# Attention denominators in four column tiles, and their inverses repeated by GpSimd before TensorE transposes them

## The edit

The denominators of each 128-feature block now go to their own 32 partitions of the PSUM bank (each of a block's four heads eight times), in four matmuls that each start and stop. All 128 partitions are copied and transposed by four full transposes, VectorE inverts one of each eight equal columns, and the second turn and the split are gone. GpSimd copies each head's inverse 32 times (`spread_heads`), and TensorE transposes these blocks, four transposes a block, into the layout of `q_T`. GpSimd's new work stands after the affine step of tile 1 in the first group and of tile 0 in the second and third. TensorE's loop over the second and third group is written out.

```diff
+    HR = 32
+    REP = HR * C // NH
...
-        z_hl = sb("z_hl", [NH, 2, GR], F32R)
+        z_rep = sb("z_rep", [P, C, TPG, P])
...
+            def spread_heads(c):
+
+                wait(pool, z_ok, c)
+                wait(pool, zb_done, c * 4 - 4)
+                pool.tensor_tensor(cols[:], eps_col[:, 0:2], eps_col[:, 0:2], ALU.add)
+                for u in range(C):
+                    heads = z_row[:, :, u * 4:u * 4 + 4].unsqueeze(3).broadcast_to([P, TPG, 4, HR])
+                    pool.tensor_copy(z_rep[:, u].rearrange("p t (h r) -> p t h r", r=HR), heads).then_inc(zrep_ok, 1)
...
                 c0 = pool.snap(b * NG + 1)
+                spread_heads(c0)
                 for i in range(TPG):
                     q_low(i, c0, 0)
                 for i in range(3):
                     affine(i, c0)
+                    if i == 1:
+                        spread_heads(c0 + 1)
...
                     for i in range(3):
                         q_low(i + 1, c, g)
                         affine(i, c)
+                        if i == 0:
+                            spread_heads(c + 1)
...
-                copy(den_sb, den_ps[0:NH, :]).then_inc(den_ok, 1)
-
-            def z_hi(c):
-                wait(act, zt_ps, c)
-                wait(act, zb_done, c * 4 - 4)
-                copy(z_hl[:, 0, :], den_ps[0:NH, :]).then_inc(zhi_ok, 1)
+                copy(den_sb, den_ps[:]).then_inc(den_ok, 1)
...
-                wait(dve, zt_ps, c - 1)
-                dve.reciprocal(z_row[:, :, 0:NH], zrow_ps[:, 0:TPG * NH].rearrange("p (t h) -> p t h", h=NH)).then_inc(z_ok, 1)
-
-            def z_low(c):
-                wait(dve, zhi_ok, c)
-                dve.tensor_tensor(z_hl[:, 1, :], den_ps[0:NH, :], z_hl[:, 0, :], ALU.subtract).then_inc(zlo_ok, 1)
+                wait(dve, zb_done, c * 4 - 4)
+                one_of_each = zrow_ps[:].rearrange("p (t h r) -> p t h r", h=NH, r=REP)[:, :, :, 0]
+                dve.reciprocal(z_row, one_of_each).then_inc(z_ok, 1)
...
-                    mm = pe.matmul(den_ps[0:NH, :], ksum_h[:, u, :], q_T[:, u, bass.ds(g * GR, GR)], start=(u == 0), stop=(u == C - 1))
+                    mm = pe.matmul(den_ps[u * HR:(u + 1) * HR, :], ksum_h[:, u, :], q_T[:, u, bass.ds(g * GR, GR)], start=True, stop=True)
...
                 wait(pe, den_ok, c)
-                pe.matmul(zrow_ps[:, 0:NH], ident, ones[:, 0:NH], start=True, stop=True)
                 for t in range(TPG):
-                    mm = pe.transpose(zrow_ps[:, t * NH:(t + 1) * NH], den_sb[:, t * P:(t + 1) * P], ident[0:NH, 0:NH])
+                    mm = pe.transpose(zrow_ps[:, t * P:(t + 1) * P], den_sb[:, t * P:(t + 1) * P], ident)
                 mm.then_inc(dt_ps, 1)
 
-            def turn_back(c):
-                wait(pe, z_ok, c)
-                for t in range(TPG):
-                    mm = pe.transpose(den_ps[:, t * P:(t + 1) * P], z_row[:, t, :], ident)
-                mm.then_inc(zt_ps, 1)
-
             def spread_z(u, c):
 
-                wait(pe, zlo_ok, c)
+                wait(pe, zrep_ok, ticks(u, c))
                 if u >= 2:
                     wait(pe, qp_ok, ticks(u - 2, c))
-                pe.matmul(zb_ps[u % 2][:], spread[:, u, :], z_hl[:, 0, :], start=True, stop=False)
-                pe.matmul(zb_ps[u % 2][:], spread[:, u, :], z_hl[:, 1, :], start=False, stop=True).then_inc(zb_done, 1)
+                for t in range(TPG):
+                    mm = pe.transpose(zb_ps[u % 2][:, t * P:(t + 1) * P], z_rep[:, u, t, :], ident)
+                mm.then_inc(zb_done, 1)
...
-                with pe.Fori(1, NG - 1) as g:
+                for g in range(1, NG - 1):
                     phase2(pe.snap(b * NG + g + 1), g, True, True)
```

More of the change, by code:

```diff
@@ L68, in wait_apart, with build @@
     eng.wait_ge(sem, value + 1)
-def build(nc, x, wq, wk, wv, wd, bq, bk, bv, bd, gamma, beta, wr, wi, fbias, dft, dft_mid, consts, spread_f, out):
+def build(nc, x, wq, wk, wv, wd, bq, bk, bv, bd, gamma, beta, wr, wi, fbias, dft, dft_mid, consts, out):
     ROWS, D = x.shape
@@ L106, in build @@
         kv_T = sb("kv_T", [P, C, P])
-        ksum_h = sb("ksum_h", [P, C, NH])
-        z_hl = sb("z_hl", [NH, 2, GR], F32R)
+        ksum_h = sb("ksum_h", [P, C, HR])
+        z_rep = sb("z_rep", [P, C, TPG, P])
         gamma_bc = sb("gamma_bc", [P, D])
@@ L113, in build @@
         bias_rows = sb("bias_rows", [P, D], F32R)
-        cst = sb("cst", [P, 3 * P + C * NH])
+        cst = sb("cst", [P, 3 * P + C * HR])
         ident, head_mask, ones = cst[:, 0:P], cst[:, P:2 * P], cst[:, 2 * P:3 * P]
-        own_head = cst[:, 3 * P:].rearrange("p (u h) -> p u h", h=NH)
-        spread = sb("spread", [NH, C, P], F32R)
+        own_head = cst[:, 3 * P:].rearrange("p (u h) -> p u h", h=HR)
         pick = sb("pick", [P, 2, P], F32R)
@@ L147, in build @@
         junk = work[:, 5, :]
-        den_sb = work[0:NH, 6, :]
-        z_row = work[:, 4, :].rearrange("p (t n) -> p t n", t=TPG)
+        den_sb = work[:, 6, :]
+        z_row = work[:, 4, 0:TPG * NH].rearrange("p (t h) -> p t h", h=NH)
         kx_T = work[:, 0:4, :]
@@ L181, in build @@
         by_sp = out_st = sems("out_st")
[L182 to L185, removed]
+        by_pool = made_by("kacc_zero kacc_ok gam_ok gb_ok qlo_ok zrep_ok") + sems("x1lo_ok")
+        kacc_zero, kacc_ok, gam_ok, gb_ok, qlo_ok, zrep_ok = by_pool[:6]
+        x1lo_ok = by_pool[6:]
@@ L186, in build @@
+        by_act = made_by("xthi rq_ok eq_ok rk_ok ek_ok khi_ok x1hi_ok kx_act kvwhi den_ok qhi_ok "
                          "sd_ok0 sd_ok1 sd_ok2 sdy_ok n_ok u_ok x3_ok x3hi ysq_ok") + sems("x1f_ok")
-        xthi, rq_ok, eq_ok, rk_ok, ek_ok, khi_ok, x1hi_ok, kx_act, kvwhi, den_ok, zhi_ok, qhi_ok = by_act[:12]
-        sd_ok, (sdy_ok, n_ok, u_ok, x3_ok, x3hi, ysq_ok), x1f_ok = by_act[12:15], by_act[15:21], by_act[21:]
-        by_dve = made_by("ln1_ok xtlo q_ok k1_ok k_ok klo_ok ksum_ok kx_dve kv_ok kvwlo z_ok zlo_ok qp_ok r1g_ok h_ok "
+        xthi, rq_ok, eq_ok, rk_ok, ek_ok, khi_ok, x1hi_ok, kx_act, kvwhi, den_ok, qhi_ok = by_act[:11]
@@ L190, in build @@
+        sd_ok, (sdy_ok, n_ok, u_ok, x3_ok, x3hi, ysq_ok), x1f_ok = by_act[11:14], by_act[14:20], by_act[20:]
+        by_dve = made_by("ln1_ok xtlo q_ok k1_ok k_ok klo_ok ksum_ok kx_dve kv_ok kvwlo z_ok qp_ok r1g_ok h_ok "
                          "bn_ok0 bn_ok1 bn_ok2 mv_ok0 mv_ok1 mv_ok2 rs_ok nm_ok rsy_ok x3lo fin_ok") + sems("x2_ok")
-        ln1_ok, xtlo, q_ok, k1_ok, k_ok, klo_ok, ksum_ok, kx_dve, kv_ok, kvwlo, z_ok, zlo_ok, qp_ok, r1g_ok, h_ok = by_dve[:15]
-        bn_ok, mv_ok, (rs_ok, nm_ok, rsy_ok, x3lo, fin_ok), x2_ok = by_dve[15:18], by_dve[18:21], by_dve[21:26], by_dve[26:]
@@ L193, in build @@
-        by_pe = made_by("q_ps kx_done ksum_ps kv_ps kvw_ps d_ps dt_ps zt_ps zb_done hs_done x3t_ps y_ps") + sems("x1t_ps") + sems("k_ps")
-        q_ps, kx_done, ksum_ps, kv_ps, kvw_ps, d_ps, dt_ps, zt_ps, zb_done, hs_done, x3t_ps, y_ps = by_pe[:12]
-        x1t_ps, k_ps = by_pe[12:16], by_pe[16:]
+        ln1_ok, xtlo, q_ok, k1_ok, k_ok, klo_ok, ksum_ok, kx_dve, kv_ok, kvwlo, z_ok, qp_ok, r1g_ok, h_ok = by_dve[:14]
+        bn_ok, mv_ok, (rs_ok, nm_ok, rsy_ok, x3lo, fin_ok), x2_ok = by_dve[14:17], by_dve[17:20], by_dve[20:25], by_dve[25:]
@@ L197, in start @@
+        by_pe = made_by("q_ps kx_done ksum_ps kv_ps kvw_ps d_ps dt_ps zb_done hs_done x3t_ps y_ps") + sems("x1t_ps") + sems("k_ps")
+        q_ps, kx_done, ksum_ps, kv_ps, kvw_ps, d_ps, dt_ps, zb_done, hs_done, x3t_ps, y_ps = by_pe[:11]
+        x1t_ps, k_ps = by_pe[11:15], by_pe[15:]
         def start(eng, made):
@@ L232, in _ @@
             sp.dma_start(bq_col[:], bq).then_inc(w_in2, 16)
-            sp.dma_start(den_sb, spread_f).then_inc(w_in2, 16)
             sp.dma_start(xb[:, 0, :], fbias.partition_broadcast(P)).then_inc(w_in2, 16)
@@ L520, in slot @@
                     x3_hi(*three)
-                if den is not None:
-                    z_hi(den)
                 if one:
@@ L568, in _ @@
                 copy_den(c0)
-                z_hi(c0)
                 for u in range(C):
@@ L625, in small_ones @@
             def small_ones():
-                dve.wait_ge(w_in2, 16 * 8)
+                dve.wait_ge(w_in2, 16 * 7)
                 dve.tensor_scalar(bk1_bc[:], bk1_bc[:], 1.0, None, ALU.add)
@@ L636, in small_ones @@
                     dve.tensor_scalar(pick[:, n, :], ones, cols[:, n:n + 1], None, ALU.mult)
-                link(dve.tensor_copy(spread[:], den_sb.rearrange("h (u n) -> h u n", u=C)))
             def bias_parts():
@@ L852, in phase2 @@
                          [(u, c + 1, g + 1) for u in (2 * n, 2 * n + 1)] if more and n in (0, 1) else (), more)
-                    if more and i == turned:
-                        z_low(c + 1)
             def phase2_end(c, b):
@@ L905, in _ @@
                 wait(dve, ksum_ps, b + 1)
```

(21 more changed lines are left out.)

## The program it belongs to

```python
q = (x @ Wq.T + bq).reshape(b, s, NH, HD)
k = (x @ Wk.T + bk).reshape(b, s, NH, HD)
v = (x @ Wv.T + bv).reshape(b, s, NH, HD)
q = jax.nn.elu(q) + 1.0
k = jax.nn.elu(k) + 1.0
kv = jnp.einsum('nshd,nshm->nhmd', k, v)
z = 1.0 / jnp.einsum('nlhd,nhd->nlh', q, k.sum(axis=1) + EPS_ATTN)
ctx = jnp.einsum('nlhd,nhmd,nlh->nlhm', q, kv, z).reshape(b, s, h)
hs = ctx @ Wd.T + bd
```

## The kernel as it stood

| | before |
|---|---|
| time, median of 3 | 2512.56 us (2511.41 to 2520.34) |
| span of the profiled execution | 2508.7 us |
| TensorE matmuls busy | 2345.4 us (93%) |
| TensorE weight loads busy (beside the matmuls) | 1763.4 us (70%) |
| VectorE busy | 1535.3 us (61%) |
| ScalarE busy | 1350.3 us (54%) |
| GpSimd busy | 864.5 us (34%) |

### Its profile

One profiled execution on the slowest core, in us unless ns is written; L12 is line 12 of the kernel. 1 busy time (PEld: TensorE's weight loads), 2 busy tenths in 40 slices (PEclk: granted clock), 3 DMA queues, 4 the chain that ended last, 5 costly groups with the idle time before them and its releaser, 6 DMA issues. The chain is left out here.

```text
span 2508.7 us, 34703 instructions
## 1 busy us (share of the span) xinstructions
PE 2345.4 (93%) x10400; PEld 1763.4 (70%) x10400; DVE 1535.3 (61%) x3424; ACT 1350.3 (54%) x2583; POOL 864.5 (34%) x665
## 2 busy tenths in 40 slices
PE   8998999989999899998989989999899999999899
PEld 4785677857777577875778757786677866778577
DVE  6455775548654586546864468554785547755577
ACT  2653556536655366544665446554466545665355
POOL 0322442334322353224523245232452224422253
PEclk9999999999999999999999999999999999999999
DMA  5100111102201022001211012110111001110011
GB/s 201 51 26 17 55 55 52 34 13 59 73 26 34 21 60 73 27 24 30 63 60 34 18 38 59 57 34 18 47 55 61 25 22 51 55 61 30 13 55 55
DMA packets 62176, 115.36 MB, mean 46 GB/s; under 512 B 6689, under 2 KB 6817, under 8 KB 62001
## 3 DMA queue, kind: packets, MB, share of 16 engines
q1 hardware_dynamic: 62000, 113.27, 14.3%
HBM read 79.69 MB, written 33.55 MB: 45 GB/s over the span
## 5 line engine op out<-in xcount | busy, mean ns | idle before, releaser
L408 ACT ACTIVATE sd<-mv,eps_col 128x1 f32<-128x1 f32 x384 | 94.2, 287 | 433.0 <-DVE mv L770 433.0
L294 POOL TENSOR_TENSOR work<-work,gamma_bc 128x512 f32<-128x512 f32 x128 | 164.7, 1287 | 471.5 <-ACT work L411 471.5
L289 POOL TENSOR_TENSOR k_acc<-k_acc,work 128x512 f32<-128x512 f32 x128 | 165.1, 1290 | 374.8 <-DVE work L712 374.8
L700 DVE SCALAR_TENSOR_TENSOR q_T<-bank,bq_col,work 128x512 f32<-128x512 f32 (+1 forms) x128 | 96.1, 751 | 273.5 <-ACT work L366 273.5
L301 POOL TENSOR_TENSOR act_T<-q_T,act_T 128x512 fp32r<-128x512 f32 x128 | 163.4, 1285 | 231.5 <-ACT act_T L345 231.5
L935 PE MATMUL bank<-act_T,w_qT 128*128 128x512 f32 x528 | 210.1, 398 | 9.7 <-DVE act_T L694 9.7
L411 ACT ACTIVATE work<-work,nm,rs 128x512 f32<-128x512 f32 x256 | 199.5, 803 | 25.3 <-DVE nm L777 25.3
L296 POOL TENSOR_TENSOR work<-work,beta_bc 128x512 f32<-128x512 f32 x128 | 204.0, 1594 | 10.0
L935 PE MATMUL bank<-w_kT,act_T 128*128 128x512 f32 x512 | 204.9, 400 | 2.1 <-DVE work L706 1.5
L937 PE MATMUL bank<-act_T,w_qT 128*128 128x512 f32 x528 | 206.0, 390 | 0.0
L936 PE MATMUL bank<-act_T,w_qT 128*128 128x512 f32 x528 | 205.6, 389 | 0.0
(11 more groups left out here) (152 smaller groups left out, 5633.5 us busy)
## 6 DMA issues: line engine op xcount, KB each, us to landing
xa<-x_dram SPq DMA_DIRECT2D x136, 256.0 KB, 2.7
xb<-x_dram SPq DMA_DIRECT2D x128, 256.0 KB, 2.9
out_dram<-x SPq DMA_DIRECT2D x128, 256.0 KB, 3.0
q_T<-dft_dram SPq DMA_DIRECT2D x2, 1024.0 KB, 10.3
x<-wr_dram SPq DMA_DIRECT2D x1, 1024.0 KB, 5.6
xa<-wi_dram SPq DMA_DIRECT2D x1, 1024.0 KB, 10.3
x1f<-wq_dram SPq DMA_DIRECT2D x1, 1024.0 KB, 14.3
x1f<-wk_dram SPq DMA_DIRECT2D x1, 1024.0 KB, 6.9
```

The costliest lines, as they stand in the source:

```text
L289: pool.tensor_tensor(k_acc[:], k_acc[:], k_f[:, i % 2, :], ALU.add).then_inc(kacc_ok, 1)
L294: pool.tensor_tensor(h[:, i % 2, :], h[:, i % 2, :], gamma_bc[:], ALU.mult).then_inc(gam_ok, 1)
L408: act.activation(sd[:, j:j + 1], mv[:, j, 1:2], ACT.Sqrt, bias=eps_col[:, eps:eps + 1]).then_inc(sd_ok[j], 1)
L700: dve.scalar_tensor_tensor(out=q_T[:, u, bass.ds(g * GR, GR)], in0=q_banks[u][:], scalar=bq1_col[:, u:u + 1], in1=e_q[:, u % 2, :], op0=AL ...
```

## Expected

TensorE, busy for 93% of the span, sets the time. Per batch -2.5 + 1.2 + (2.7 - 0.3) x 2 - 1.3 - 2.3 is about -0.1 us; with a little off for dropped splits, 2508 us, range 2472 to 2550.

## Timing with the edit

New time over old: 1.0077, so slower.

| | before | after |
|---|---|---|
| time, median | 2512.77 us (2511.41 to 2520.34, 4 runs) | 2532.61 us (2531.89 to 2533.93, 4 runs) |
| ratio to before | | 1.0077, 95% interval 1.0061 to 1.0093 |
| span of the profiled execution | 2508.7 us | 2530.3 us |
| TensorE matmuls busy | 2345.4 us (93%) | 2265.1 us (90%) |
| GpSimd busy | 864.5 us (34%) | 939.8 us (37%) |

The kernel became 0.8% slower, although TensorE, which sets its time, has 80.3 us less to do: its idle time (span less busy time) grew from 163.3 to 265.2 us, by 101.9 us, and the difference of 21.6 us is what the span grew by. First the groups of instructions of after by line and shape (count | busy us, mean ns of one | idle time before them and what ended it).

What follows compares the result with a forecast made beforehand.

Steps and rivals of the forecast that it cites:

- The column tiles: TensorE's four denominator matmuls: partial overlap, neighbours only, five steps in place of eight, 2.3 us, 1.3 us saved.
- The eight transposes that spread half of the inverses: TensorE's spreading: two sets of four transposes cost 0.8 us where a pair of products took 1.13 us, 0.3 us saved.
- the first set of a batch: Denominators at a batch's start: this set hides its copies and gains some 2.5 us.
- GpSimd's copy of 128x512: GpSimd's repeat of the inverse: taken as 0.9 us, between the memset's 0.52 us and the two-input operation's 1.29 us.
- The wait in the first group: TensorE waiting for GpSimd's repeats in a batch's first group: costs some 1.2 us.
- The waits in the second and third group: Transposes of GpSimd's repeats end 2.7 us later than the old spreading in each group, less 0.3 us saved a pair.
- The 2.3 us at the second group's entry: Saving per batch of 2.3 us, since one denominator set runs at 6.18 us after an idle time.
- the 2465 us that the prediction gave for it: Case of full overlap of the four column tiles in the denominators: the kernel would take some 2465 us.

## Looking back

### Why the prediction was wrong

The change lost 20 us (2512.77 to 2532.61 us) where 2508 us was forecast, within 2472 to 2550 us. The main cause: GpSimd's repeats of the inverses stand behind an affine step that waits for ScalarE, so TensorE idles for 4.3 us in a batch's first group and 2.6 us in each of the next two (76.4 us in all), and then works part of the next stretch at 1.2 GHz. With nothing but the repeats put ahead of that step the kernel took 2457.15 us, 0.9766 of before. That the same wait, filled with matmuls of no use, gave 2504.33 us shows the clock's share, 28 us. A second cause stands at the entry of the second group: attention's wait for GpSimd's low part of q grew from 7.1 us to 44.1 us in all, nearly all of it there. With ScalarE's step ahead of it moved earlier, and nothing else, the kernel took 2477.67 us. The two waits outweigh what the change spares TensorE: 80.3 us less of busy matmuls stand against 101.9 us more of idle time.

- **The column tiles.** The prediction let only neighbouring tiles overlap, since each fp32 matmul is two instructions: 2.3 us for a set of four denominator matmuls. They overlapped nearly whole: from 3.53 us (285.54 to 289.07 us before) to 1.00 us (286.24 to 287.24 us after). The saving was put too low, at 1.3 us for 2.5 us a set. The Trainium skill, "TensorEngine Tiling (Array Packing)", Key Properties, says that tiles work independently and run matmuls in parallel; this trace agrees, with 1.00 us for four tiles where one tile took 3.53 us.
- **The smaller prices.** The eight transposes that spread half of the inverses take 0.87 us (308.50 to 309.37 us), near the 0.8 us assumed; the first set of a batch, made ahead of attention, gained 3.8 us where 2.5 us was reckoned. GpSimd's copy of 128x512 took 0.61 us, less than the 0.9 us taken.
- **The wait in the first group, the step that failed first.** The prediction put the wait for the repeats there at "some 1.2 us", without its working. The wait was 4.3 us, and from attention of tile 2 to that of tile 3 the first batch went from 4.29 us to 8.87 us, 4.6 us lost. What the tiles and the dropped turn saved ahead of that point brought TensorE there earlier (7.6 us in the first batch, 230.3 in place of 237.92 us), while GpSimd's affine step, which hangs on attention and ScalarE and hardly on the denominators, moved only by 4.5 us (235.44 to 230.93 us): 3.8 us by the batch's earlier start and 0.7 us by a wait of VectorE that went away. Every microsecond saved ahead of a wait that something else ends is added to the wait.
- **The waits in the second and third group.** It was forecast that the transposes of the repeats would end some 2.7 us later than the old spreading, a loss of 2.4 us a group; TensorE's wait was 2.6 us, but the clock after it was left out. From attention of tile 1 to that of tile 2, the second group of the first batch lost 3.8 us (7.77 to 11.59 us). The third group lost 2.4 us (7.77 to 10.18 us) in the three batches in which the clock stayed up, as forecast, and 3.7 to 3.8 us in the other five.
- **The 2.3 us at the second group's entry.** The prediction counted them as gained, since one set of denominators ran at 6.18 us there. Nothing of it came: the set now takes 1.43 us, but attention still starts 6.6 us after the set's start, because VectorE's scaling, ScalarE's rounding and GpSimd's low part of q, which had been running beside those slow denominators, became the wait once they were short (4.7 to 5.6 us a batch). With ScalarE's rounding alone moved to the head of the slot (the work on one tile) ahead of that entry this wait fell from 44.1 us to 5.0 us and the kernel took 2477.67 us.
- **The range.** It held the time, in part by luck: the tiles saved more than was reckoned and the waits cost more, and the two errors offset each other. The direction was wrong. The overlap came nearly whole, and the time was 2532.61 us, not the 2465 us that the prediction gave for it (without its working). With the repeats moved ahead, and so without most of the waits for them, it was 2457.15 us.

The three runs agree on the sizes. With the repeats moved, 73.0 us of waiting for them vanished, 33.0 us came up ahead of a later step of TensorE (the transposes of x3, which wait for ScalarE) and attention's wait fell by 4.5 us; 31 of the 75 us remain, near the 28 us that filling the wait gave back, and the same matmuls were busy for 33.2 us less (2231.9 against 2265.1 us). All three runs keep the column tiles, the copies, the full transposes and TensorE's written-out loop, and all three are faster than before (ratios 0.9766, 0.9849 and 0.9955), so none of these by itself made the kernel slower. Whether both moves together give the sum of their gains wasn't tried.

### What to carry to other kernels

When the limiting engine is relieved ahead of a point where it meets another engine's result, work out that engine's time of delivery first: if its chain doesn't hang on the relieved work, the saving only lengthens the wait. Put a new helper step into the helping engine's list where its input becomes ready, not behind a step that is itself waiting. An idle time of TensorE should be priced with the clock of the stretch after it, read from the rows.

### What the hardware did that was not expected

Four 32-column tiles in fp32, eight instructions issued in order with two for each tile, ran 3.5 times as fast as four matmuls into one tile (1.00 us for 3.53 us), against an estimate that in-order pairs would leave five steps of eight. GpSimd copied 128x512 float32 elements, each source element read 32 times, in 0.61 us, less than half of its two-input operation of that size (1.29 us).

The clock fell after idle times of 2.6 us too, though not each time: after the wait of the second group in the first batch eight transposes took 1.97 us (granted clock 0.50), after that of the third 1.21 us (granted clock 1.00), and with no wait ahead of them 1.03 us. Of the 16 such waits in the eight batches, 13 were followed by slower transposes (1.4 to 2.0 us) and three by 1.21 us.
